# Graph network: the end of each edge convolution regrouped by four blocks, with its root products in the last turn

## The diff under test

The root products move from behind the last turn into it: TensorE computes five of seven groups ahead of the last edge terms, and VectorE adds the bias ahead of the last two additions of edge terms. The gathered row ends are waited for and finished in seven groups (six of four blocks, one of one) instead of five of five. In the first convolution the selector's products are spread over three PSUM banks, three groups of them ahead of the turn of the last maximum. In the second, ScalarE takes the sum of squares of each block (with the mean as its bias) and the last subtraction and scaling; VectorE keeps the mean, the variance and the inverse root, and the output is stored in seven parts.

```diff
         lt, sc, ct, cc = sem("last_turned"), sem("carries"), sem("carry_turned"), sem("carry_copied")
-        rgd = [sem(f"ends_gathered_{g}") for g in range(NB // ENDS)]
+        rgd = [sem(f"ends_gathered_{g}") for g in range(NG)]
+        meaned, squared, moved = sem("means"), sem("squares_summed"), sem("means_scaled")
+        rows_of = lambda g: slice(GROUPS[g][0], GROUPS[g][0] + GROUPS[g][1])
         cgd, res, ost = sem("carries_selected"), sem("result"), sem("out_stored")
...
             if layer == 1:
-                for g in range(NEND):
-                    blk = slice(g * ENDS, (g + 1) * ENDS)
+                for g in range(NG):
+                    blk = rows_of(g)
                     sp.wait_ge(res, g + 1)
                     sp.dma_start(out.rearrange("(i p) f -> p i f", p=P)[:, blk, :], m.x[:, blk, :]).then_inc(ost, 16)
-                sp.wait_ge(ost, 16 * NEND)
+                sp.wait_ge(ost, 16 * NG)
         @b.gpsimd
         def _(g):
...
                 nc.gpsimd.indirect_dma_start(rg[:, i, :], None, d.run,
-                                             bass.IndirectOffsetOnAxis(m.endi[:, i:i + 1], 0)).then_inc(rgd[i // ENDS], 16)
-            for r in rgd:
-                g.wait_ge(r, 16 * ENDS)
+                                             bass.IndirectOffsetOnAxis(m.endi[:, i:i + 1], 0)).then_inc(rgd[i // GROUP], 16)
+            for r, (a, n) in zip(rgd, GROUPS):
+                g.wait_ge(r, 16 * n)
         @b.scalar
         def _(a_):
...
             if layer == 1:
-                for g in range(NEND):
-                    square_root(nc, a_, m, ROOTS_SAGE + 4 * NEND + g + 1, m.st2[:], slice(g * ENDS, (g + 1) * ENDS))
+                def sum_squares(g):
+                    a, n = GROUPS[g]
+                    a_.wait_ge(meaned, g + 1)
+                    for i in range(a, a + n):
+                        summed = nc.scalar.activation(cg[:, i, :], m.y[:, i, :], ACT.Square, bias=m.st1[:, i:i + 1],
+                                                      accum_out=m.st2[:, i:i + 1])
+                    summed.then_inc(squared, 1)
+                def apply_norm(g):
+                    a, n = GROUPS[g]
+                    a_.wait_ge(moved, g + 1)
+                    for i in range(a, a + n):
+                        done = nc.scalar.activation(m.x[:, i, :], m.y[:, i, :], ACT.Identity, bias=m.st1[:, i:i + 1],
+                                                    scale=m.st2[:, i:i + 1])
+                    done.then_inc(res, 1)
+                for g in range(NG + 2):
+                    if g < NG:
+                        sum_squares(g)
+                    if 1 <= g <= NG:
+                        square_root(nc, a_, m, ROOTS_SAGE + 4 * NEND + g, m.st2[:], rows_of(g - 1))
+                    if g >= 2:
+                        apply_norm(g - 2)
         @b.vector
         def _(v):
...
                                         ALU.add).then_inc(added, 1)
+            def take_roots(groups):
+                for g in groups:
+                    a, n = GROUPS[g]
+                    v.wait_ge(rd, g + 1)
+                    nc.vector.tensor_tensor(root[:, a:a + n, :], blocks_of(m.ps[:, g % PBANKS, 0:n * D]),
+                                            bc_mid(m.bias[:, layer, :], n), ALU.add).then_inc(rc, 1)
             for k in range(TN):
...
                     elif j in ESTART:
+                        if k == TN - 1 and ESTART[j] >= NEG - 2:
+                            take_roots(range(3) if ESTART[j] == NEG - 2 else range(3, NG))
                         add_terms(k, ESTART[j])
...
                                          ALU.add, ALU.max).then_inc(sc, 1)
+            if layer == 0:
+                def select(groups):
+                    for g in groups:
+                        a, n = GROUPS[g]
+                        v.wait_ge(ends, g + 1)
+                        nc.vector.tensor_scalar(m.sel[:, a * P:(a + n) * P], m.ps[:, 2 + g % 3, 0:n * P], m.col[:], None,
+                                                ALU.is_equal).then_inc(seld, 1)
+                select(range(3))
             v.wait_ge(ct, 1)
             nc.vector.tensor_copy(carr[:], m.ps[:, 7, 0:D]).then_inc(cc, 1)
-            for g, (a, n) in enumerate(GROUPS):
-                v.wait_ge(rd, g + 1)
-                nc.vector.tensor_tensor(root[:, a:a + n, :], blocks_of(m.ps[:, 2 + g % 2, 0:n * D]),
-                                        bc_mid(m.bias[:, layer, :], n), ALU.add).then_inc(rc, 1)
             if layer == 0:
-                for g, (a, n) in enumerate(GROUPS):
-                    v.wait_ge(ends, g + 1)
-                    nc.vector.tensor_scalar(m.sel[:, a * P:(a + n) * P], m.ps[:, 4 + g % 2, 0:n * P], m.col[:], None,
-                                            ALU.is_equal).then_inc(seld, 1)
-            for g in range(NB // ENDS):
-                blk = slice(g * ENDS, (g + 1) * ENDS)
+                select(range(3, NG))
+            for g in range(NG):
+                blk = rows_of(g)
                 v.wait_ge(cgd, g + 1)
-                do(nc.vector.tensor_tensor(cg[:, blk, :], blocks_of(m.ps[:, g, 0:ENDS * D]),
+                do(nc.vector.tensor_tensor(cg[:, blk, :], blocks_of(m.ps[:, g, 0:GROUPS[g][1] * D]),
                                            bc_last(m.nocarry[:, blk], D), ALU.add))
-            v.wait_ge(rc, NG)
-            copied = 0
...
-                v.sem_inc(res, 1)
+            for g in range(NG + 2):
+                if g < NG:
+                    blk = rows_of(g)
+                    v.wait_ge(rgd[g], 16 * GROUPS[g][1])
+                    do(nc.vector.tensor_tensor(rg[:, blk, :], rg[:, blk, :], cg[:, blk, :], ALU.max))
+                    do(nc.vector.tensor_tensor(rg[:, blk, :], rg[:, blk, :], bc_last(some[:, blk], D), ALU.mult))
+                    do(nc.vector.tensor_tensor(rg[:, blk, :], rg[:, blk, :], root[:, blk, :], ALU.add))
+                    do(nc.vector.scalar_tensor_tensor(m.y[:, blk, :], rg[:, blk, :], 0.01, rg[:, blk, :], ALU.mult,
+                                                      ALU.max))
+                    if layer == 0:
+                        v.sem_inc(ydone, 1)
+                    if layer == 1:
+                        do(nc.vector.tensor_tensor(m.y[:, blk, :], m.y[:, blk, :], m.x[:, blk, :], ALU.add))
+                        do(nc.vector.tensor_reduce(m.st1[:, blk], m.y[:, blk, :], AX.X, ALU.add))
+                        nc.vector.tensor_scalar(m.st1[:, blk], m.st1[:, blk], -1.0 / D, None, ALU.mult).then_inc(meaned, 1)
+                if layer == 0 and g >= 2:
+                    table_low(nc, v, m, q, g - 2)
+                if layer == 1 and g >= 2:
+                    blk = rows_of(g - 2)
+                    inverse_root(nc, v, do, m, ROOTS_SAGE + 4 * NEND + g - 1, m.st2[:], blk)
+                    nc.vector.tensor_tensor(m.st1[:, blk], m.st1[:, blk], m.st2[:, blk], ALU.mult).then_inc(moved, 1)
+                if layer == 1 and 1 <= g <= NG:
+                    v.wait_ge(squared, g)
+                    variance(nc, m, rows_of(g - 1))
         @b.tensor
         def _(pe):
...
                 mm.then_inc(terms, 1)
+            def roots(groups):
+                for g in groups:
+                    a, n = GROUPS[g]
+                    if g >= PBANKS:
+                        pe.wait_ge(rc, g - PBANKS + 1)
+                    for j in range(n):
+                        mm = nc.tensor.matmul(m.ps[:, g % PBANKS, j * D:(j + 1) * D], m.xT[:, (a + j) * P:(a + j + 1) * P],
+                                              m.wmr[:, layer, D:2 * D], start=True, stop=True)
+                    mm.then_inc(rd, 1)
             def turn(k, odd, half, first, more):
...
                 for e in range(NEG):
+                    if not more and e == NEG - 1:
+                        pe.wait_ge(picked, PBANKS * TN)
+                        roots(range(PBANKS))
                     edge_terms(k, odd, half, first, e)
...
                     pick_by_bank(k + 1, 1 - odd, half + odd, False)
+            def turn_last():
+                pe.wait_ge(ran, T)
+                nc.tensor.transpose(m.ps[0:D, 6, 0:P], msg[:, (TN - 1) % 2, TURN - 1, :], m.ident[:]).then_inc(lt, 1)
+                pe.wait_ge(sc, 1)
+                nc.tensor.transpose(m.ps[:, 7, 0:D], carT[:], m.ident[0:D, 0:D]).then_inc(ct, 1)
             for b in range(NB - BANKED):
...
             turn(TN - 1, 1, TN // 2 - 1, False, False)
-            pe.wait_ge(ran, T)
-            nc.tensor.transpose(m.ps[0:D, 6, 0:P], msg[:, (TN - 1) % 2, TURN - 1, :], m.ident[:]).then_inc(lt, 1)
...
-                    nc.tensor.transpose(m.ps[:, 7, 0:D], carT[:], m.ident[0:D, 0:D]).then_inc(ct, 1)
+            roots(range(PBANKS, NG))
             if layer == 0:
...
                 for g, (a, n) in enumerate(GROUPS):
-                    if g >= 2:
-                        pe.wait_ge(seld, g - 1)
+                    pe.wait_ge(rc, PBANKS)
+                    if g >= 3:
```

(16 more changed lines are left out.)

## The computation

```python
def _egnn_conv(x, src, dst, edge_attr, W_msg, W_edge, W_root, b):
    msg = x[src] @ W_msg + edge_attr @ W_edge
    agg = jax.ops.segment_max(msg, dst, num_segments=x.shape[0])
    agg = jnp.where(jnp.isneginf(agg), 0.0, agg)
    return agg + x @ W_root + b
...
c1 = jax.nn.leaky_relu(_egnn_conv(X, src, dst, edge_attr, W1_msg, W1_edge, W1_root, b1))
c2 = jax.nn.leaky_relu(_egnn_conv(c1, src, dst, edge_attr, W2_msg, W2_edge, W2_root, b2))
return c2
...
x = _layernorm(x + _L3_gnn_ref(x, edge_index, ...), axis=-1)
```

## Where the time went without the edit

| what | value |
| --- | --- |
| median of 3 runs (lowest, highest) | 2343.49 us (2341.65, 2346.58) |
| profiled execution, its span | 2344.37 us, 2342.6 us |
| busy over the span: TensorE, VectorE, ScalarE, GpSimd | 85%, 73%, 39%, 56% |
| TensorE idle before the turn of the last maximum (second convolution) | 14.95 us |
| VectorE idle before the last two additions of edge terms (second convolution) | 3.95 us, 2.69 us |

### One profiled run, no edit

How to read it: one execution, slowest core, us unless ns; L and a number is a source line. 1 busy time by engine, 2 the same in 40 slices (tenths; PEclk the granted TensorE clock), 3 DMA queues, 4 the chain that set the end, 5 groups by cost and what they waited for, 6 DMA issues and landing times. The chain is left out here.

```text
span 2342.6 us, 59625 instructions
## 1 busy us (share of the span) xinstructions
PE 1986.9 (85%) x23672; PEld 1892.9 (81%) x23672; DVE 1711.5 (73%) x4701; ACT 921.1 (39%) x1320; POOL 1316.1 (56%) x1025
## 2 busy tenths in 40 slices
PE   5294549999999999999978959989999679999952
PEld 4142229999999999999978958989999669999952
DVE  8997996555555555555745579979888758988957
ACT  0295540000000000000013446579898518989820
POOL 0380008777877777877300024347777746777763
PEclk9995559999999999999988979999999869999975
DMA  3397002232232223223100078644545414545431
GB/s 142 105 385 283 1 5 22 23 33 23 23 33 22 23 23 33 23 23 33 19 8 1 2 254 315 245 125 136 167 133 167 117 43 136 172 133 167 129 119 40
DMA packets 150652, 227.45 MB, mean 97 GB/s; under 512 B 87633, under 2 KB 109809, under 8 KB 147090
## 3 DMA queue, kind: packets, MB, share of 16 engines
q1 hardware_dynamic: 68754, 186.03, 22.4%
q0 software_dynamic: 74688, 28.51, 12.5%
q10 hardware_dynamic: 6976, 9.75, 1.4%
HBM read 123.37 MB, written 100.84 MB: 96 GB/s over the span
## 5 line engine op out<-in xcount | busy, mean ns | idle before, releaser
L656 PE MATMUL ps<-parts,at 128*128 128x192 f16 x11250 | 944.9, 247 | 20.5 <-DVE parts L755 10.5
L656 PEld LDWEIGHTS ps<-parts,at 128*128 128x128 f16 x11250 | 936.4, 98 | 23.4 <-issue 19.3
L698 POOL DMA_INDIRECT weight_matrix<-w,place x392 | 612.0, 1561 | 166.7 <-issue 95.9
L1628 POOL DMA_INDIRECT messages_c<-y_table,srci_sb x504 | 502.0, 996 | 217.9 <-issue 143.5
L1836 PE MATMUL ps<-yparts,source_onehots_c 128*128 128x192 f16 x7000 | 616.5, 249 | 6.5 <-DVE source_onehots_c L1711 6.5
L1836 PEld LDWEIGHTS ps<-yparts,source_onehots_c 128*128 128x128 f16 x7000 | 583.5, 99 | 8.8 <-DVE source_onehots_c L1711 7.0
L726 ACT ACTIVATE ea_limbs<-ea_in,ea_scale 128x392 f16<-128x392 f32 x32 | 19.9, 621 | 739.7 <-DMA ea_in<-in_eaT 731.6
L784 DVE SCALAR_TENSOR_TENSOR t<-ps,coef,g 128x96 f32<-128x96 f32 x400 | 127.2, 318 | 245.0 <-PE ps L656 242.5
L1711 DVE TENSOR_SCALAR source_onehots_c<-sources_spread,shift 128x1280 f16<-128x1280 f16 x512 | 286.3, 569 | 0.3
L1656 ACT ACTIVATE source_gaps_c<-sources_spread,unshift 128x1280 f16<-128x1280 f16 x188 | 255.8, 1361 | 35.8 <-DVE source_onehots_c L1711 21.7
L1760 DVE SCALAR_TENSOR_TENSOR messages_c<-messages_c,brk 128x96 f32<-128x96 f32 x784 | 251.6, 321 | 17.3
(11 more groups left out here) (386 smaller groups left out, 1865.0 us busy)
## 6 DMA issues: line engine op xcount, KB each, us to landing
weight_matrix<-blank SPq DMA_DIRECT2D x27, 1600.0 KB, 19.8
weights<-weight_matrix SPq DMA_DIRECT2D x25, 1728.0 KB, 8.5
run_max<-messages_c SPq DMA_DIRECT2D x28, 960.0 KB, 4.7
ea_c<-edge_limbs SPq DMA_DIRECT2D x28, 896.0 KB
edge_limbs<-ea_limbs SPq DMA_DIRECT2D x128, 98.0 KB
run_max<-messages_c SPq DMA_DIRECT2D x28, 384.0 KB
sources_spread<-sources_by_tile ACTq DMA_DIRECT2D x26, 320.0 KB, 3.5
messages_c<-y_table,srci_sb POOLq DMA_INDIRECT x504, 2.5
```

The source lines that it names most:

```text
L656: mm = nc.tensor.matmul(m.ps[:, bank, 0:2 * D], m.at[:, s, blk * P:(blk + 1) * P], parts[:, s, :], start=(s == 0), stop=(s == NB - 1))
L698: nc.gpsimd.indirect_dma_start(cells, bass.IndirectOffsetOnAxis(m.place[:, t:t + 1], 0), m.w[:, t:t + 1], None, compute_op=ALU.add).then_i ...
L1628: nc.gpsimd.indirect_dma_start(msg[:, k % 2, j, :], None, d.yt, bass.IndirectOffsetOnAxis(m.srci[:, k * TURN + j:k * TURN + j + 1], 0)).th ...
```

## On the chip

The edit saved 1.2% of the run time.

The changed kernel took 2317.1 us (median of 4 runs, 2316.15 to 2318.07) against 2343.62 us for the kernel before (4 runs, 2341.65 to 2346.58). The ratio is 0.9881, with a 95% interval of 0.987 to 0.9892: 26.5 us faster by the medians. The profiled execution took 2316.15 us, with a span of 2314.1 us.

What follows compares the result with a forecast made beforehand. The prediction took VectorE's finishing and GpSimd's gathers of row ends to bound the second end together, and the gathers the first. Savings of 15.5 and 5.5 us gave 2343.5 - 21 = 2322.5 us, range 2317 to 2330.

Steps and rivals of the forecast that it cites:

- Root products in the last turn cost nothing there: Last turn: root products and sums fit TensorE's 14.95 us and VectorE's 3.95 and 2.69 us idle, so should cost nothing.
- VectorE at about 5 us a group, level with the gathers, and ScalarE keeping up: Second convolution's end: four-block groups take VectorE about 5 us, near four gathers of 1.3 us; both bound, if ScalarE keeps up.
- The forecast's terms for a group: VectorE's finishing of four blocks: six wide operations of 0.53 us, seven or eight small ones of 0.17, about 5 us.
- The rival of a slower ScalarE: ScalarE over 10 us a group, root products delaying the last turn: end slips some 25 us, about 2348 us; slower 0.02.
- The second end, 15.5 us forecast: Second convolution's end: finishing starts near 2287.3, group five's gathers land near 2312.3, end near 2323.5; saves about 15.5 us.
- The first end, 5.5 us forecast: First convolution's end: finishing starts near 1894 but gathers stay; ends near 1924.5 instead of about 1930, saving about 5.5 us.

## Looking back

### Why the direction was right and the size too small

**Main cause.** The kernel became 26.5 us faster mainly because both ends of the edge convolutions became shorter. The first end runs from the last message gather of the first convolution's turns to the first message gather of the second convolution, the second end from the last message gather to the end of the kernel. In the traces the first became 7.7 us shorter (70.8 to 63.1) and the second 16.8 us (72.1 to 55.3), 24.5 us together. Changed in the second convolution alone the kernel took 2330.66 us against 2346.94 for the kernel before beside it; changed in the first alone, 2339.08. In the second end two bounds had to go. The root products stood ahead of the carry products and held VectorE back until 21.5 us after the last running maximum; it now starts after 10.8. And VectorE then needed 41.5 us to finish; with ScalarE's squares and scaling it needs 35.7, level with GpSimd's gathers of row ends, for none of which it waited before. In the first end finishing began some 13 us sooner after the turns, and there too the gathers of row ends now decide: VectorE waits 6.1 us for them.

**Root products in the last turn cost nothing there: right.** From the turns' last gather to the end of the last running maximum of the second convolution it was 5.6 us before (2276.05 - 2270.48) and 5.7 after (2264.52 - 2258.82), and the turns as a whole took no longer (326.4 and 326.7 us before, 324.4 and 324.1 after). With the roots alone moved, the kernel took 2333.34 us, 13.6 less.

**VectorE at about 5 us a group, level with the gathers, and ScalarE keeping up: right.** The sixth group starts 4.9 us after the fifth (2299.65 - 2294.78), and VectorE waits for gathers 1.7 us in all. The forecast's terms for a group, six wide operations of 0.53 us and up to eight of 0.17, add up to only 4.5 us; a wide one took 0.56 us and the next began 0.59 us after it. With squares and norm put back on VectorE a group took 7.5 us and the second end 13.4 us more. Of the second end's 16.8 us, the roots alone gave 9.5, and all but ScalarE's part gave 3.4. The lighter finishing with the roots at their old place was not run.

**The rival of a slower ScalarE: did not happen.** Its work on a group, four squares with their sums, a root and four scalings, takes about 3.1 us (2287.85 to 2290.92), not over 10, and no row of a table load stands between the three functions. The Trainium skill, in "ScalarE: Activation LUTs", section "Table sets: the hidden batching unit", says that tables are loaded as named sets and that cheap functions such as identity stand in every set. The trace agrees: the root begins 0.09 us after the last accumulator read began (2289.21 to 2289.30), and the scaling, an identity, 0.09 us after the root began.

**The second end, 15.5 us forecast, 16.8 measured: a term mis-sized.** The failing step took the 1.3 us spacing of the gathers of row ends, an average over a stretch where some of them ran longer beside VectorE's wide operations, as their pace after the change. They ran 1.25 us apart (30.1 us for 24 steps against 31.8), so the sixth group started 35.1 us after the last running maximum (2299.65 - 2264.52) and not 36.3 (2312.3 - 2276.05), and the last arithmetic came 46.5 us after it, not 47.5; the shorter stretch behind it, up to the end of the span, gave most of the rest (3.1 us against 3.5). With the second convolution alone changed the gathers took 30.2 us again, and though finishing started 1.5 us later than in the changed kernel, the second end was only 0.5 us longer. Its last arithmetic came after 47.0 us, so a part of this small miss lies within what differs between executions.

**The first end, 5.5 us forecast, 7.7 measured: a term mis-sized.** That the gathers of row ends decide after the change was right: the last one began 39.9 us after the turns' last message gather in both kernels. The failing step was the tail behind the last gather, up to the message table's last low parts. It was put at about 11.7 us (1924.5 - 1912.82) against about 17.2 before (1930 - 1912.82); the traces show 10.1 and 17.8. The last rows were finished 5.3 us after the last gather began, and the table products' chain took 4.8 us more. The tail hardly scatters: it was 10.1 and 10.2 us in the other two traces with a changed first convolution, 17.8 us where the first convolution ran the code of before, and 12.3 us with the roots alone moved.

**The rest.** The two ends miss by 3.5 us in all. Some 2 us of the 26.5 us remain, and their cause stays open. The turns took 324.4 and 324.1 us in the changed kernel, 326.4 and 326.7 in the one before; but with only one convolution changed they took 326.4 and 327.1 us in changed code and 326.9 and 326.2 in unchanged code. In all six traces turns below 325 us occur only in changed code, in four of its eight stretches, which is too few to tell the change from chance. The work ahead of the turns, whose code is the same everywhere, took 1546.6 to 1552.6 us. Twelve later runs of the kernel before spread over 11 us (2340.32 to 2351.59). The range, 13 us wide, was built on one trace and held no room for that scatter.

### What to carry to other kernels

When a stage ends in a chain of producers (here gathers, carries, a finishing engine), find the first start and the pace of each. Moving the start helps only up to the pace of the slowest: in the first end, finishing began some 13 us sooner and the end became 7.7 us shorter, as the gathers stayed. In the second end the earlier start alone saved 9.5 us, and the lighter finishing engine on top of it brought 16.8. Regrouping by itself can cost: in the second end, seven smaller groups on the same engine took 6.9 us more than five, and paid when another engine took four of the ten wide operations. Work that fits an idle gap of an earlier turn is worth moving there even when it is cheap, if its place in the queue holds up something longer.

### What the runs showed of the hardware

The same fp32 root product took half as long where it stood right behind a busy stretch. In the last turn of the first convolution forty of them took 4.71 us at a granted clock of 1.00 (2.4 GHz), right behind such a stretch. At the old place in the second convolution, behind 15 idle us and the first sixteen of them, 34 took 7.57 us at 0.50 (1.2 GHz). These are the windows of the changed kernel around its first root products, with the busy time of TensorE, its weight loads, VectorE, ScalarE and GpSimd, and then clock, DMA share and GB/s:

```profile
1856.30:1861.00 4.70, 4.70 (x45) 4.67 (x43) 4.20 (x13) 2.87 (x1) 3.67 (x4) 1.00 0.82 226
1867.00:1869.50 2.50, 2.45 (x10) 2.21 (x10) 0.89 (x2) 0.00 (x0) 1.89 (x3) 0.50 0.18 38
```

and this one is of the kernel before:

```profile
2280.90:2288.40 7.50, 7.50 (x34) 7.31 (x34) 2.40 (x5) 0.00 (x0) 5.67 (x7) 0.50 0.20 42
```

The ten products left over, behind 5.89 idle us, ran at 0.50 again although they too stand in the last turn: 0.25 us each instead of 0.12.

GpSimd's gathers of row ends ran long only beside VectorE's wide operations, and not always. In the kernel before, 7 of 25 in the second convolution took over 1.05 us instead of 0.94, all beside the finishing. In the changed kernel none did there, though 18 of them began during the finishing; single VectorE operations rose from 0.56 to 0.62 us instead. In its first convolution three gathers still took 1.19 to 1.30 us beside operations of the same width, so narrower groups alone do not keep them short. The Trainium skill, in "GPSIMD Engine Reference", section "Specifications", says that GpSimd shares its SBUF interfaces with VectorE, with contention when VectorE's instruction has two SBUF inputs. The trace agrees in that long gathers and long operations with two SBUF inputs stand beside each other; that one slows the other, and which gives way, was not tried.
